# Cross-attention and a quantised feed-forward on eight cores: other places for loads, a norm and a clearing ahead of attention

## The edit

- `load_ctx(2)` is issued ahead of the second half of the key weights and of the mask.
- GpSimd issues packing's first three loads (512 KB each) only after the first context quarter has been split; packing's VectorE steps are spread from product 6 on, not from product 4.
- The norm of x stands beside the fifth value product (36), not beside product 48; its four turns stand beside products 49, 51, 53 and 55, not 51 to 54.
- GpSimd clears head 0's constant rows ahead of the last two packing pieces, not ahead of the last.
- The key and value loads of head 1 are issued in `project`, behind the stores of the fifth and the seventh query product, not at the beginning of `attend`; the broadcast load of the value bias follows the loads of head 2.

```diff
-    beside[first_out[3] + 3].append(("norm", 0))
+    beside[first_out[2] + 4].append(("norm", 0))
     for t in range(XT):
-        beside[first_out[3] + 6 + t].append(("turn", t))
+        beside[first_out[3] + 4 + 2 * t].append(("turn", t))
...
-    LEAD, END = 4, first_out[4] + 2
+    LEAD, END = 6, first_out[4] + 2
...
+            load_ctx(2)
             load_w(1)
             sp.dma_start(front.mask_raw[Front.MASK_ROW:Front.MASK_ROW + 1, :], mask).then_inc(front.mask_loaded, 16)
-            load_ctx(2)
             load_ctx(3)
...
                     front.load_key_b(sp, 1, front.head(1), k_parts, 1)
+                if outs[o] == queries[4]:
+                    front.load_key_a(sp, 1, front.head(1), k_parts, 1)
+                if outs[o] == queries[6]:
+                    front.load_val(sp, 1, front.head(1), v_parts, 1)
...
             make_identity(nc, pool, ident, consts)
+            pool.wait_ge(ctx_lo, DK)
             for i in range(A_RING):
                 load(i)
             for i in range(len(PIECES)):
-                if i == len(PIECES) - 1:
+                if i == len(PIECES) - 2:
                     pool.wait_ge(packed_done, i)
                     pool.wait_ge(made, first_out[4])
                     front.clear(pool, 0, first)
...
-            front.load_key_a(sp, 1, heads[1], k_parts, 1)
-            load_val(1)
             for i in range(Front.STAGES):
                 sp.wait_ge(front.stored[i], 16 * len(range(i, Front.BLOCKS, Front.STAGES)))
-            sp.dma_start(bv_all, bv.rearrange("(o n) -> o n", o=1).to_broadcast([P, FEATS])).then_inc(bv_loaded, 16)
             for h in range(1, HEADS):
                 ahead = h + HEAD_RING - 2
                 if ahead < HEADS:
...
                     load_val(ahead)
+                if h == 1:
+                    sp.dma_start(bv_all, bv.rearrange("(o n) -> o n", o=1).to_broadcast([P, FEATS])
+                                 ).then_inc(bv_loaded, 16)
                 place_max(h)
```

## The program it belongs to

```python
def xattn(q_in, ctx):                      # q_in = layernorm(x); 16 heads of 64
    qw = (q_in @ Wq + bq).reshape(B, M, 16, 64)
    kw = (ctx @ Wk + bk).reshape(B, 1601, 16, 64)
    vw = (ctx @ Wv + bv).reshape(B, 1601, 16, 64)
    a = softmax(where(key_mask, einsum('bmhd,bnhd->bhmn', qw, kw) / 8, -inf))
    return einsum('bhmn,bnhd->bmhd', a, vw).reshape(B, M, 1024) @ Wo + bo

x = x + xattn(layernorm(x), ctx)
y = layernorm(x)
gate, up = fp4_linear(y, w_gate), fp4_linear(y, w_up)      # 512 -> 1408, blocks of 16
x = x + fp4_linear(silu(gate) * up, w_down)                # weights and inputs snapped to FP4
```

## The kernel as it stood

| what | value |
|---|---|
| time, median of 3 runs | 709.06 us (706.33 to 709.7) |
| the profiled execution: its time, and the span of its slowest core (core 2) | 710.8 us, 709.0 us |
| spans of the cores in it | 695.3 to 709.0 us |
| busy in the span: TensorE, VectorE, GpSimd, ScalarE | 90%, 77%, 63%, 49% |
| TensorE busy, granted clock, 10 to 20 us | 8.06 of 10 us, 1.00 |
| the same, 30 to 40 us | 7.67 of 10 us, 0.83 |
| the same, 100 to 120 us (value products) | 20.00 of 20 us, 1.00 |
| the same, 150 to 160 us | 3.76 of 10 us, 0.90 |
| the same, 160 to 170 us | 10.00 of 10 us, 0.76 |
| the same, 180 to 190 us | 5.80 of 10 us, 0.94 |
| the same, 190 to 200 us | 8.80 of 10 us, 0.72 |
| the same, 210 to 230 us | 12.92 of 20 us, 0.82 |
| SyncE issues head 0's first key load, for which it waits on the last value product | at 179.43 us |

### One profiled run, no edit

The page is one execution under the profiler, slowest core; times in us unless marked ns, Lnnn a source line. Parts: engine busy times, 40 slices in busy tenths (PEclk is TensorE's granted clock), DMA queues, the critical chain, the costliest instruction groups (busy, mean ns, idle before and its releaser), DMA issues. The chain is left out here.

```text
span 709.0 us, 9711 instructions; the slowest of 8 cores (695.3 to 709.0 us)
## 1 busy us (share of the span) xinstructions
PE 636.7 (90%) x3151; PEld 525.4 (74%) x3151; DVE 544.2 (77%) x982; ACT 346.2 (49%) x632; POOL 444.5 (63%) x395
## 2 busy tenths in 40 slices
PE   5699899969686899999999999999987966799997
PEld 4699788848564677777777777777766865799996
DVE  2398998896756788888888888998644688877665
ACT  3432123322214677777777877887853411222221
POOL 2038686724827577787777778777836425766652
PEclk9999999998897899999999999999987977999999
DMA  8778989975888855666666666551301000000001
GB/s 228 222 255 244 330 227 304 314 232 197 213 247 200 174 133 126 139 131 143 148 148 148 150 148 145 126 133 43 120 15 60 1 0 1 0 1 2 1 1 60
DMA packets 63413, 97.62 MB, mean 138 GB/s; under 512 B 6017, under 2 KB 43010, under 8 KB 63362
## 3 DMA queue, kind: packets, MB, share of 16 engines
q1 hardware_dynamic: 61138, 88.34, 46.9%
q0 software_dynamic: 2224, 8.65, 4.4%
HBM read 63.87 MB, written 32.00 MB: 135 GB/s over the span
## 5 line engine op out<-in xcount | busy, mean ns | idle before, releaser
L829 POOL TENSOR_TENSOR att_acc<-att_acc,att_p_hi 128x512 f32<-128x512 f32 x157 | 202.1, 1287 | 45.1 <-ACT att_p_hi L971 26.8
L971 ACT ACTIVATE att_p_hi<-att_s_bank 128x512 fp32r<-128x512 f32 x208 | 124.9, 600 | 73.7 <-PE att_s_bank L889 68.6
L1004 DVE TENSOR_TENSOR att_p_lo<-att_s_bank,att_p_hi 128x512 fp32r<-128x512 f32 x208 | 140.1, 674 | 10.0 <-ACT att_s_bank L973 9.4
L234 DVE TENSOR_REDUCE front_pmax<-att_c_bank 128x1 f32<-128x512 f32 x180 | 120.7, 672 | 12.1 <-PE att_c_bank L224 12.1
L973 ACT ACTIVATE att_s_bank<-att_s_bank 128x512 f32<-128x512 f32 x208 | 124.7, 600 | 0.0
L452 POOL TENSOR_TENSOR proj_a<-proj_a,proj_magic 128x1024 f32<-128x1024 f32 (+1 forms) x19 | 39.9, 2102 | 85.3 <-DVE proj_magic L640 85.2
L508 PE MATMUL proj_obank<-proj_w_hi,front_arena 128*128 128x512 f32 x208 | 68.0, 405 | 0.0
L508 PE MATMUL proj_obank<-front_arena,proj_w_hi 128*128 128x384 f32 (+2 forms) x224 | 61.0, 355 | 7.4 <-DVE front_stage L673 5.8
L888 PE MATMUL att_s_bank<-front_arena 128*128 128x512 f32 x143 | 60.8, 425 | 3.0 <-DMA front_arena<-front_nmax_rows 2.7
L889 PE MATMUL att_s_bank<-front_arena 128*128 128x512 f32 x143 | 57.5, 402 | 0.0
L899 PE MATMUL att_o_bank<-att_p_hi,front_arena 128*128 128x512 f32 x143 | 57.2, 400 | 0.0
(11 more groups left out here) (239 smaller groups left out, 1598.4 us busy)
## 6 DMA issues: line engine op xcount, KB each, us to landing
dram_v_parts<-front_stage SPq DMA_DIRECT2D x26, 512.0 KB, 5.8
front_arena<-dram_k_parts SPq DMA_DIRECT2D x33, 400.5 KB, 6.0
front_arena<-dram_v_parts SPq DMA_DIRECT2D x11, 832.0 KB, 8.8
dram_k_parts<-front_stage SPq DMA_DIRECT2D x16, 384.0 KB, 3.7
proj_a<-in_w_gate_up POOLq DMA_DIRECT2D x11, 512.0 KB, 6.5
front_arena<-dram_q_parts SPq DMA_DIRECT2D x36, 128.0 KB, 6.5
att_val<-dram_v_parts SPq DMA_DIRECT2D x5, 832.0 KB, 9.8
dram_q_parts<-front_stage SPq DMA_DIRECT2D x8, 512.0 KB, 4.4
```

Source lines behind the costliest of these rows:

```text
L234: return self.nc.vector.tensor_reduce(self.pmax[h % 2][:, qt, c:c + 1], bank[:], AX.X, ALU.max)
L829: nc.gpsimd.tensor_tensor(acc[h % 2][:], acc[h % 2][:], p_hi[e % HI_RING][:].bitcast(F32), ALU.add).then_inc(summed, 1)
L971: nc.scalar.activation(p_hi[e % HI_RING][:], s_bank[e % S_RING][:], ACT.Exp, scale=DH ** -0.5).then_inc(hi_made, 1)
L1004: nc.vector.tensor_tensor(p_lo[e % LO_RING][:], s_bank[e % S_RING][:], p_hi[e % HI_RING][:].bitcast(F32), ALU.subtract).then_inc(lo_made, 1)
```

## Expected

TensorE was taken to bound everything up to attention's first head. Gains of 4, 8, 3.5 and 2.5 us sum to 18 us; with a part reappearing as waits on VectorE, the forecast was 694 us, between 686 and 704.

## Measured

Run time went down by 0.5%.

The changed kernel takes 704.81 us (median of 15 runs), the kernel before 708.26 us on the same chip: a ratio of 0.995, with a 95% interval of 0.9935 to 0.9964. That is 3.5 us faster, where 14 to 15 were forecast.

The account below looks back on a forecast made before the run.

Parts of the forecast that it names:

- The norm and the turns: Value products: the 2.7 us norm wait, the 4.0 us turning-bank wait and some 1.5 of clock go, together 8 us.
- The earlier clearing of head 0's constant rows: GpSimd, after the last value product: clearing starts near 179.4, not 182.97, giving back 3.5 of a 5.4 us wait.
- The opening: First products: second opening wait (1.9), 2.3 us behind the third context quarter and the slowed clock go, 4 us.
- The loads of heads 1 and 2: Queries and head 0's start: head 2's 5.5 us query wait vanishes, the maxima wait may grow by 3; net 2.5 us.
- The rest that VectorE would take: Up to attention's first head: a part of the 18 us sum reappears as waits on VectorE, leaving 694 us.
- The slower outcome: Attention's start and value products: 713 us if head 0's maxima waited for head 1's loads and norm starved banks; chance 0.05.

## Afterwards

### Why the prediction was wrong

The forecast was 694 us from a sum of 18 us; the kernel took 704.81, 3.5 us less than before. The direction was right, the size was not.

**The main cause.** TensorE's waits ahead of attention were counted as time to be won, but behind them stood other resources with little time to spare: VectorE, and in the opening and the hand-over the DMA queue. The waits went and came back a few microseconds later. With 12 of 16 columns of two packing steps taken off VectorE in both kernels the change is worth 8.1 us and not 3.5; with the clearing put back alone the kernel is no slower, 0.9921 of the kernel before, where the whole change is at 0.995; and with 1.5 MB of head 1's loads left out cores 0 to 3 end 5 to 8 us earlier.

**The norm and the turns, forecast at 8 us: the step that failed.** The forecast said that the seven microseconds of norm fall into the value products, "where no wait of TensorE on it shows". That no wait shows says that the banks were not yet all full; it doesn't say that VectorE had time. Before, it was busy for 34.91 of 40 us between 110 and 150 us, and where the norm now falls five of the six banks on the slowest core still waited for it; with the norm there it is busy for 38.45, the six banks fill, and TensorE loses 6.1 us between products 42 and 45. The old place gave 6.4 us back: the wait for the single turning bank, 3.4 to 4.0 us on every core, and the clock behind it, which in 160 to 170 us is now 1.00 and was 0.76, as forecast. The 2.7 us for the norm stood on the slowest core alone, on the others 0.4 or less. With norm and turns put back alone the kernel took 708.53 us against 710.62 before: the move is worth 1 to 3 us.

**The earlier clearing of head 0's constant rows, forecast at 3.5 us.** TensorE's 5.4 us wait for it went entirely and product 61 started 8.0 us earlier than before, and still the step is worth nothing. VectorE took the first part: the split of the last query weights and a packing piece stood ahead of the first maxima, and from product 61 to 62 TensorE took 8.0 us instead of 4.7. The rest went to stores: the banks of the last query products are emptied into stage buffers whose stores stand behind 2.5 MB of head loads, and on the slowest core ScalarE waited 7 us for one of them (three of the eight cores did not wait). With 1.2 MB of these loads issued later that wait was gone on all cores, and on cores 0 to 3 the stretch from product 60 to 65 gained 1.4 us where it had lost 1.4.

**The opening, forecast at 4 us.** The waits that were to go went, and product 8 started 4.8 us earlier. But product 10 started only 2.3 earlier and the first value product 1.7. The forecast had noted that the fourth context quarter "still stands behind as many bytes" and gave it no price: ScalarE waited 6.0 to 9.5 us for that quarter before it emptied the next bank, and TensorE stood for 1.9 to 3.0 us ahead of product 10, on all cores. On the slowest core (timelines of ScalarE and TensorE):

```profile
32.67 1.50 ACT L555 ACTIVATE front_arena<-proj_raw 128x1540 fp32r<-128x1540 f32 x1 [8.62 <-DMA proj_raw<-in_ctx_t]
```

```profile
36.71 0.59 PE L513 MATMUL proj_obank<-front_arena,proj_w_hi 128*128 128x384 f32 x2 [2.97 <-DVE front_stage L678]
```

So the term was about twice too large: it was counted at the opening and not at the end of the stretch. What took the last 0.6 us is open.

**The loads of heads 1 and 2, forecast at 2.5 us net.** Right in sum, 1.7, and too small in both parts. On the slowest core the wait for head 0's maxima grew by 6.4 us, from 2.7 to 9.1, where 3 were forecast; by the medians of the cores head 0's start lost 4.3 us and head 1's start gained 6.0. The 2.7 were hardly a wait for the transfer: on the seven other cores the profile of before puts 2.5 us at this place down to TensorE's own sequencer (L297). SyncE's timeline in the changed kernel shows why the wait grew: the values of head 1 go out directly ahead of the maxima.

```profile
205.12 0.47 SPq L213 DMA_DIRECT2D front_arena<-dram_v_parts  x1
205.64 4.42 SPq L218 DMA_DIRECT2D front_arena<-front_nmax_rows  x2
```

The Trainium skill ("DMA: Bandwidth & Descriptors", section "Queues, rings and completion order") says that each DMA engine takes one queue's descriptors in the order of its ring. The trace agrees: two transfers of 2 KB, issued by 210.1 us, released TensorE at 215.5, and with head 1's transfers cut the wait on this core fell from 9.1 to 2.5 us.

**The rest that VectorE would take.** The forecast kept 3 us of the 18 for it (709 less 18 is 691), without working it out. By the pair of kernels with less packing work VectorE holds about 4.6 us (8.1 less 3.5); it was the DMA queue, in the opening and the hand-over, that was missing from that allowance.

**The slower outcome.** As the way to 713 us the forecast named that the maxima wait for head 1's loads and that the norm starves the output banks. Both happened, at 6.4 and 6.1 us, and the kernel still came out 3.5 us faster, as the old place of norm and turns and head 1's earlier start gave as much back.

### What to carry to other kernels

A wait of the bounding engine is worth no more than the spare time of whatever it reaches next. Before counting it, look at how busy the engine is that takes over the work, and at which transfers stand ahead of the next thing waited for. A ring of buffers hides an almost full engine: no wait shows until a few more microseconds of work fill it. So count how many buffers are full at the place into which work is to move: here five of six on the slowest core, and two or three at the place it left. And a small transfer that something waits for should not be issued right behind a large one on the same queue.

### What the runs showed of the hardware

VectorE's split of a weight half (a subtraction with two inputs, 128x2048) takes 2.28 us alone. In the changed kernel the last three of the five take 3.99, 3.43 and 3.80 us by the median of the cores, because GpSimd's packing runs at that moment; in the kernel before the medians are 2.28 to 2.32, so these collisions give VectorE 4.3 us more. From two timelines of the changed kernel:

```profile
179.88 3.82 DVE L593 TENSOR_TENSOR proj_w_lo<-proj_wraw,proj_w_hi 128x2048 fp32r<-128x2048 f32 x1 [1.12 <-ACT proj_w_hi L550]
```

```profile
171.87 0.15 POOL L182 MEMSET front_arena<- 128x62 f32 x1 [1.97 <-PE proj_obank L513]
...
179.83 1.72 POOL L459 TENSOR_TENSOR kept_d_grid<-proj_a,proj_magic 128x704 bf16<-128x704 f32 x1
```

GpSimd's packing step (L459) ends at 181.55; the split, issued at 179.88, ends at 183.70, that is 2.15 us after it, near the time that a split takes alone. The Trainium skill ("SBUF — State Buffer", section "SBUF: two separate sides") says that the two engines share a port pair as an exclusive lock, which a VectorE operation with two SBUF inputs and a GpSimd operation that reads SBUF take in turn, each for its whole length. The trace agrees. The earlier clearing itself caused this collision, as it pushed GpSimd's packing piece onto the split: with the clearing put back alone, the last split takes 2.29 us. The slowed split of 106.40 us stands ahead of the norm, but with norm and turns put back it still took 3.94 us, and products 42 to 45 took 9.4 us, where with the norm among them they took 11.9 to 14.5: most of the stall there is the norm's.
